# Reordering the opening: two chunks' statistics ahead of the wait for constants, one half chunk normalised on VectorE, the output matrix centred earlier

## The edit

- VectorE takes the statistics of chunks 0 and 1 before it waits for the constants, where it took those of chunk 0 alone.
- ScalarE's exponential of A_log moves behind its normalisations of chunk 1; an exponential of a constant stands in its old place. VectorE's negation of the result moves too, behind the statistics of all chunks.
- TensorE's wait for `wa` moves from before the first transpose to before the first projection.
- The last half chunk (chunk 3, b = 1) is normalised by VectorE in four `tensor_scalar` instructions, no longer by ScalarE.
- The row sums and the centring of `wout` on VectorE move from behind the four `parts` to ahead of them.

```diff
@@ ScalarE
-            act.wait_ge(s_alog, LEAD + 1)
-            nc.scalar.activation(negA[:], negA[:], ACT.Exp).then_inc(s_ea, 1)
             act.wait_ge(s_fill, LEAD + 1)
+            nc.scalar.activation(cg[:, 0:1], ones[:, 0:1], ACT.Exp)
             ch.begin(0, 0)
 
             for c in range(CH + 2):
                 for b in range(NB):
-                    if c < CH:
+                    if c < CH and (c, b) != (CH - 1, 1):
                         act.wait_ge(a_xnmr, LEAD + c * 2 + b + 1)
                         at_least(act, a_xt_ps, (c - 2) * 2 + b + 1)
                         for j in range(J):
                             last = nc.scalar.activation(xnA[:, c % 2, b, j], Xv[:, c, b, j], ACT.Identity,
                                                         bias=nmrx[:, c, b, j:j + 1], scale=rstdx[:, c, b, j:j + 1])
                         last.then_inc(a_xn, 1)
+                if c == 1:
+                    act.wait_ge(s_alog, LEAD + 1)
+                    nc.scalar.activation(negA[:], negA[:], ACT.Exp).then_inc(s_ea, 1)
@@ VectorE
             first_stats(0)
+            first_stats(1)
             dve.wait_ge(s_const, LEAD + 16 * len(CON))
             nc.vector.tensor_scalar(negA[:], negA[:], 85.0, None, ALU.min).then_inc(s_alog, 1)
             nc.vector.tensor_scalar(diagD[:], ident[:], -1.0 / D, dp[:, 0:1], ALU.add, ALU.mult)
-            dve.wait_ge(s_ea, LEAD + 1)
-            nc.vector.tensor_scalar(negA[:], negA[:], -1.0, None, ALU.mult)
             dve.wait_ge(s_wdt, LEAD + 1)
...
-            for c in range(1, CH):
+            for c in range(2, CH):
                 first_stats(c)
-            x_shift(CH - 1, 1)
-            for c in range(CH):
-                parts(c)
-            nc.vector.memset(carry[0:32], 0.0)
             do(nc.vector.tensor_reduce(wsum[:], wout[:], AX.X, ALU.add))
             for b in range(NB):
                 nc.vector.scalar_tensor_tensor(wout[:, b], wsum[:, b:b + 1].to_broadcast([P, P]), -1.0 / D, wout[:, b], ALU.mult,
                                                ALU.add)
+            x_shift(CH - 1, 1)
+            dve.wait_ge(s_ea, LEAD + 1)
+            nc.vector.tensor_scalar(negA[:], negA[:], -1.0, None, ALU.mult)
+            dve.wait_ge(a_xnmr, LEAD + 2 * CH)
+            at_least(dve, a_xt_ps, (CH - 2) * 2)
+            for j in range(J):
+                last = nc.vector.tensor_scalar(xnA[:, (CH - 1) % 2, 1, j], Xv[:, CH - 1, 1, j], rstdx[:, CH - 1, 1, j:j + 1],
+                                               nmrx[:, CH - 1, 1, j:j + 1], ALU.mult, ALU.add)
+            last.then_inc(a_xn, 1)
+            for c in range(CH):
+                parts(c)
+            nc.vector.memset(carry[0:32], 0.0)
@@ TensorE
-            pe.wait_ge(s_alog, LEAD + 2)
 
             def turn(c):
                 for b in range(NB):
-                    pe.wait_ge(a_xn, LEAD + c * 2 + b + 1)
+                    pe.wait_ge(a_xn, LEAD + (c * 2 + b + 1 if c < CH - 1 else 2 * CH))
...
             for c in range(CH + 1):
                 if c < CH:
                     turn(c)
+                if c == 1:
+                    pe.wait_ge(s_alog, LEAD + 2)
                 if c:
                     project(c - 1)
```

## The computation

```python
x = x + _layernorm(_L0_attn_ref(_layernorm(x), Wxproj, Wdt, bdt, Wxs, A_log, Wout, Dp))

def _L0_attn_ref(x, Wxproj, Wdt, bdt, Wxs, A_log, Wout, Dp):
    proj = jnp.einsum('bld,pd->blp', x, Wxproj)
    dt_part = proj[..., :dt_rank]
    B_part = proj[..., dt_rank:dt_rank + N]
    C_part = proj[..., dt_rank + N:]
    dt = jax.nn.softplus(jnp.einsum('blr,or->blo', dt_part, Wdt) + bdt)
    A = -jnp.exp(A_log)
    A_bar = jnp.exp(dt * A)
    Bx = dt * B_part * jnp.einsum('bld,nd->bln', x, Wxs)
    ...                       # h = a_t * h + bx_t, over the tokens
    hc = hs * jnp.swapaxes(C_part, 0, 1)
    y = jnp.einsum('lbn,dn->bld', hc, Wout)
    return y + Dp * x
```

## Where the time went without the edit

| | |
|---|---|
| median of 3 runs | 680.41 us (678.76 to 682.44) |
| the profiled execution's own time | 683.49 us |
| its span | 681.7 us |
| TensorE busy | 519.0 us (76%) |
| VectorE busy | 400.6 us (59%) |
| ScalarE busy | 354.5 us (52%) |
| GpSimd busy | 310.6 us (46%) |
| mean granted TensorE clock | 0.865 |
| the chain that ended last | PE 47%, DVE 21%, ACT 9%, issue 8%, POOL 7%, DMA 5% |

### Profiler output for the unedited kernel

How to read it: one execution, slowest core, us unless ns; L and a number is a source line. 1 busy time by engine, 2 the same in 40 slices (tenths; PEclk the granted TensorE clock), 3 DMA queues, 4 the chain that set the end, 5 groups by cost and what they waited for, 6 DMA issues and landing times.

```text
span 681.7 us, 13654 instructions
## 1 busy us (share of the span) xinstructions
PE 519.0 (76%) x3941; PEld 382.7 (56%) x3943; DVE 400.6 (59%) x1565; ACT 354.5 (52%) x848; POOL 310.6 (46%) x332
## 2 busy tenths in 40 slices
PE   1748646388786518888999993369999999999925
PEld 1446315356564414443343442269999999999922
DVE  4789758845332339996247878944455555544434
ACT  3823634344343236664366752546666666666623
POOL 3604300157888735541011211047677766667534
PEclk9976765589898859999799996579999999999967
DMA  8501259112333321100001011111111111111156
GB/s 198 136 0 34 66 196 391 13 42 45 48 41 44 32 66 33 32 1 1 1 1 31 17 32 31 17 29 48 47 48 49 47 47 47 49 44 51 37 188 197
DMA packets 47288, 42.24 MB, mean 62 GB/s; under 512 B 15345, under 2 KB 41322, under 8 KB 46730
## 3 DMA queue, kind: packets, MB, share of 16 engines
q1 hardware_dynamic: 31658, 25.35, 11.6%
q0 software_dynamic: 10368, 15.82, 10.4%
q10 hardware_dynamic: 5216, 0.52, 0.5%
HBM read 26.23 MB, written 15.30 MB: 61 GB/s over the span
## 4 chain that ended last, share of the span: by engine, by line
PE 47%; DVE 21%; ACT 9%; issue 8%; POOL 7%; DMA 5%; ACTq 1%; SPq 0%; DVEq 0%; POOLq 0%
PE bank L1973 19%; PE banks L1994 5%; PE bank L1994 5%; POOL sum_dram L692 4%; ACT arena L979 2%; PE bank L1887 2%; PE bank L1781 2%; POOL arena L676 2%; ACT xnf L802 2%; DVE st L1060 1%; PE bank L1920 1%; DVE arena L1384 1%; ACT row L921 1%; DVE hit L1196 1%; DMA wgu<-y_dram 1%
## 5 line engine op out<-in xcount | busy, mean ns | idle before, releaser
L1973 PE MATMUL bank<-arena 128*128 128x128 f32 x1136 | 140.4, 278 | 0.4 <-ACT arena L1034 0.4
L1973 PEld LDWEIGHTS bank<-arena 128*128 128x128 f32 x1136 | 134.2, 194 | 0.7 <-ACT arena L1034 0.7
L1590 DVE TENSOR_TENSOR arena<-arena,bank 128x512 f32<-128x512 f32 x71 | 48.8, 688 | 82.1 <-PE bank L1973 82.1
L771 POOL DMA_INDIRECT y_dram<-arena,sidx x71 | 69.9, 985 | 44.3 <-DVE arena L1595 40.7
L1020 ACT ACTIVATE arena<-wgu 128x1024 f32 x71 | 74.9, 1057 | 26.6 <-PE bank L1973 26.2
L763 POOL DMA_INDIRECT arena<-x3row_dram,gidx x71 | 68.8, 969 | 40.9 <-issue 21.0
L709 POOL TENSOR_TENSOR rstd<-ve,mhalf 128x4 f32<-128x4 f32 x23 | 24.1, 1049 | 91.7 <-DVE ve L1341 89.8
L1026 ACT ACTIVATE arena<-bank 128x512 f32<-128x512 f32 x71 | 42.4, 597 | 42.7 <-PE bank L1973 42.7
L676 POOL DMA_INDIRECT arena<-x1row_dram,idx x32 | 31.4, 982 | 43.8 <-DVE idx L1293 34.3
L692 POOL DMA_INDIRECT sum_dram<-arena,idx x28 | 44.2, 1577 | 10.8 <-issue 8.2
L979 ACT ACTIVATE arena<-bank 128x512 f32<-128x512 f32 x64 | 33.0, 602 | 23.8 <-PE bank L1887 23.8
(11 more groups left out here) (384 smaller groups left out, 1141.8 us busy)
## 6 DMA issues: line engine op xcount, KB each, us to landing
wgu<-in_wgu SPq DMA_DIRECT2D x1, 4096.0 KB, 23.5
wgu<-y_dram SPq DMA_DIRECT2D x8, 512.0 KB, 6.9
X<-in_x SPq DMA_DIRECT2D x8, 256.0 KB, 5.1
sum_dram<-zero POOLq DMA_DIRECT2D x8, 256.0 KB, 4.2
x1row_dram<-row SPq DMA_DIRECT2D x8, 256.0 KB, 2.4
w<-in_w SPq DMA_DIRECT2D x1, 2048.0 KB, 9.4
arena<-in_wd SPq DMA_DIRECT2D x1, 2048.0 KB, 14.2
acc<-sum_dram SPq DMA_DIRECT2D x8, 256.0 KB, 2.9
```

The source lines that it names most:

```text
L771: nc.gpsimd.indirect_dma_start(y_dram, bass.IndirectOffsetOnAxis(ap=sidx1[:, o.n:o.n + 1].bitcast(U32), axis=0), yr[:, o.ring], None).then ...
L1590: nc.vector.tensor_tensor(gl[:, m.pair], sgl[:, m.pair], bank[3 + m.pair][:], ALU.mult).then_inc(f_gated, 1)
L1973: last = nc.tensor.matmul(bank[first + m.pair][:, h * P:(h + 1) * P], wnow[:, m.pair, at_:at_ + P], xrT[:, m.ring], start=True, stop=True)
```

## Expected

The prediction took ScalarE, delayed by the wait for the constants, to be on the path in the first 38 us; gains of 2.2 + 1.6 + 0.9 = 4.7 us, counted as 4.5, gave 675.9 us, range 672.5 to 679.7.

## Measured

Change in run time: -0.49%.

| | before | after |
|---|---|---|
| median of 18 runs each | 682.07 us | 678.22 us |
| lowest to highest | 678.76 to 683.09 us | 676.69 to 679.93 us |
| the profiled execution's own time | 683.49 us | 679.42 us |
| its span | 681.7 us | 677.6 us |
| mean granted TensorE clock | 0.865 | 0.864 |

The ratio of after to before is 0.9951, with a 95% interval of 0.9941 to 0.9961: 3.3 us of 682, or 3.9 us by the two medians. The kernel is faster, by just under 0.5%. The median of before over 18 runs is 1.7 us above the one of the three runs that stood ahead of the prediction.

The account below looks back on a forecast made before the run.

Parts of the forecast that it names:

- a sum of 4.7 us counted as 4.5: Opening: 2.2 + 1.6 + 0.9 = 4.7 us gained; everything behind moves forward by nearly that, counted as 4.5 us.
- The likeliest class given: Whole kernel: faster by over 0.5%, chance 0.65; within 0.5% had 0.31, slower by over 0.5% had 0.04.
- statistics of chunk 1 ahead of the constants: Opening: ScalarE's sixteen normalisations end at about 16.4 instead of 18.9; less 0.2 us for the exponential, about 2.2 us gained.
- last half chunk on VectorE: Last chunk: ScalarE does four normalisations instead of eight, 1.6 us gained; VectorE does four in about 1.1 us while otherwise waiting.
- output matrix centred earlier: Before the softplus: reduction and centring, 0.94 us, leave the path for VectorE's idle time before the first projection; 0.9 us gained.
- the wait for constants: Opening: VectorE waits 1.10 us for the last constant, so ScalarE starts at 11.10 instead of about 9.75.
- The way to the other side: TensorE's granted clock, 0.865 on average, comes out 3% lower: some 9.6 us lost, time about 685 us.

## Looking back

### Why the prediction was right, and where it was not

**The outcome.** The forecast was 675.9 us within 672.5 to 679.7, for a sum of 4.7 us counted as 4.5; measured were 678.22 us against 682.07, a ratio of 0.9951 (0.9941 to 0.9961), so 3.3 us, or 3.9 us by the medians. As a ratio the forecast was 0.9934 (675.9 of 680.41), so the gain was forecast too large. The likeliest class given was faster by over 0.5%; the result lies just on the other side of that bound. About 1.7 us of the distance between 675.9 and 678.22 is the starting point, as the kernel before took 682.07 us over 18 runs and 680.41 us in the three that the forecast began from.

**The main cause.** The opening's chain up to the softplus was shortened by 3.97 us (its first instruction on VectorE starts at 33.76 instead of 37.73), and everything behind moved forward with it: 3.9 us at the search, 4.1 us at the end of the span. Read along the chain, TensorE's first projection started 2.35 us earlier (18.91 instead of 21.26), since the statistics of chunk 1 no longer stood behind the constants, but took 0.71 us longer (3.23 instead of 2.52). VectorE's two waits between its parts (by which it takes the four projections apart, one after the other), 0.46 and 1.05 us, went away, since ScalarE had one half chunk less to normalise. The 0.86 us of centring left the stretch behind the parts. That is 2.35 - 0.71 + 1.51 + 0.86 = 4.01 us, against 3.97 measured.

| step | forecast | measured on the trace | how |
|---|---|---|---|
| statistics of chunk 1 ahead of the constants | 2.2 us | 2.32 us; 2.17 us | this step alone put the softplus at 35.41 instead of 37.73; the change without it at 35.93 instead of 33.76 |
| last half chunk on VectorE | 1.6 us | 1.65 us | the change without it at 35.41; 0.19 us of it is a first projection that ended later in that execution |
| output matrix centred earlier | 0.9 us | 0.86 us | the change without it does the work between 33.95 and 34.81 |
| sum | 4.7 us | 3.97 us together | see the next point |

**The term that was missing.** The forecast took the first projection (two matmuls of 128x512, which the profile counts as four) to last as long as before the change and let VectorE's parts begin right behind its normalisation. The projection took 3.23 us where it had taken 2.52, and VectorE waited 0.51 us for it. TensorE runs at one of two rates here. Of the four entries of the projection, the first three followed each other at 0.85 us after the change (starts 18.91, 19.76, 20.62, 21.47); before it only the first did, and the last two followed at 0.43 us (starts 21.26, 22.11, 22.75, 23.18, next instruction at 23.61). The projection, reached 2.35 us sooner, fell almost whole into the slow stretch.

What TensorE did before has a part in it. With one unused matmul of 128x512 put into its idle gap ahead, the eight transposes before the projection took 1.11 us instead of 1.94 and the projection 1.88 us. The parts then began at 21.48 instead of 22.17, with no wait for TensorE, and the lead at the softplus became 4.67 us. Of these 0.70 us some 0.2 are not the projection's, since VectorE came to its normalisation 0.22 us sooner there (20.25 instead of 20.47), the constants having landed sooner. Against the change with the output matrix centred behind the parts again, where VectorE's normalisation started at 20.26 and the projection took 3.62 us, the parts began 0.88 us earlier. So it is shown that the slow first projection costs the chain 0.5 to 0.9 us, by the execution. That 4.67 us is also the forecast sum is in part chance: the projection there was quicker than the 2.52 us that the forecast took, and VectorE's normalisation, which ended 1.66 us behind it, set the start of the parts.

TensorE's own past does not settle the length. With the early statistics alone and with only the last half chunk put back on ScalarE, its instructions start within 0.01 us of each other up to the first projection, which took 2.77 us in one and 3.62 us in the other. What decides between them stays open. It bears on the table: both kernels have the softplus at 35.41, though only one centres the output matrix early, and with a projection of 3.62 us the early statistics alone would have led by about 1.5 us instead of 2.32 (an estimate, 2.32 less 0.85). The profile's granted clock reads 1.00 throughout 0 to 38 us before the change and 0 to 33 after, and doesn't show the two rates.

The Trainium skill, in "TensorE: Matmul & The Clock Gate", Part 1, says that the array idles at 1.2 GHz and reaches 2.4 GHz only once it has been kept busy, so that the default state is the throttled one. By that rule the trace agrees: 3.62 us at the slowest and 1.88 us at the fastest for the same two matmuls, a factor of 1.93, and the fast ones stood behind an extra matmul. The same page warns in its caveats on traces that the clock events recorded there have been seen to be unreliable. The 1.00 beside matmuls of half the rate would fit that, but whether a recorded event was wrong or none was recorded there is not shown.

**What delayed the old opening.** The forecast named the wait for constants. That wait, ahead of ScalarE's first normalisations, is half of it. Before the change VectorE waited 1.10 us for the last constant, and then another 1.03 us for the first product of TensorE, which started at 11.80 us with the constants in since 10.8. The constants did not hold TensorE: fourteen matmuls that needed none of them, put first in its stream, also started only at 11.81, behind two memsets that were over at 2.8 us. Its stream opens with the raising of several dozen semaphores, which the profile doesn't list; that these take the time was not tried. The change hides both waits behind the statistics of chunk 1, so that the size of the step (2.2 us forecast, 2.35 at the start of the first projection) came out right with half of the reason, which is luck.

**The work moved to VectorE is free only while the first projection is slow.** The forecast had VectorE do it while it would wait for that projection. Four normalisations there took 1.20 us instead of the 1.1 us forecast, and with the centring they fit into the wait: without the normalisation VectorE idled 2.08 us there, without the centring 0.91 us, with both 0.51 us. With the extra matmul the projection was over at 19.8 us and VectorE's normalisation at 21.45; there that work is itself on the path.

**The way to the other side.** The forecast named one way to a slower kernel, a mean granted TensorE clock 3% lower. It was 0.865 before and 0.864 after.

**What the time does not show.** Timed against the kernel before, the change without the VectorE normalisation has a ratio of 0.9953 (0.9935 to 0.9972) and without the earlier centring 0.9947 (0.9923 to 0.9971), no worse than the whole. That the two steps are worth anything in device time is thus not shown by timing; it rests on the trace, where the mark is 1.65 and 1.05 us later. Single executions drift apart behind the opening by more than that, as the next table shows. With only the statistics of chunk 1 put back behind the constants the ratio is 0.9991 (0.9976 to 1.0006), and with this step of the change alone 0.9964 (0.9941 to 0.9987): this step does show in the time.

Starts of the same instructions in one execution of each kernel, us, with the lead over the kernel before in brackets:

| kernel | softplus | search key | linear attention, first transpose of its output | end of span |
|---|---|---|---|---|
| before | 37.73 | 95.0 | 344.8 | 681.7 |
| the change | 33.76 (3.97) | 91.1 (3.9) | 340.7 (4.1) | 677.6 (4.1) |
| without early statistics | 35.93 (1.80) | 93.0 (2.0) | 340.4 (4.4) | 676.9 (4.8) |
| without VectorE's half chunk | 35.41 (2.32) | 92.1 (2.9) | 341.5 (3.3) | 678.4 (3.3) |
| without early centring | 34.81 (2.92) | 92.1 (2.9) | 339.4 (5.4) | 678.1 (3.6) |
| early statistics alone | 35.41 (2.32) | 90.9 (4.1) | 339.3 (5.5) | 674.1 (7.6) |
| the change, one extra matmul | 33.06 (4.67) | 90.1 (4.9) | 339.4 (5.4) | 674.2 (7.5) |

Where the leads jump, TensorE's rate differs. Chains of the kernel before and of the one with the early statistics alone, between 70 and 91 us (start us, us, what):

```profile
78.94 3.53 PE bank L1680 x4
...
87.04 3.53 PE bank L1680 x4
```

```profile
76.61 2.77 PE bank L1684 x4
...
83.96 2.52 PE bank L1684 x4
```

The same two groups of four entries took 3.53 and 3.53 us in one and 2.77 and 2.52 in the other, 1.77 us together, which is the jump of the lead from 2.32 to 4.1. The stretch of 292 to 345 us, by engine (bounds us, length, TensorE busy us and count, granted clock, DMA share, GB/s), of the kernel before and of the change without the early centring:

```profile
292.00:345.00 53.00, 48.07 (x424) 0.90 0.00 1
```

```profile
292.00:345.00 53.00, 47.56 (x416) 0.97 0.01 1
```

There the granted clock is 0.90 in one and 0.97 in the other, that is, more of the stretch at the upper of the two levels.

### What to carry to other kernels

Put work that needs only what has already landed ahead of a wait for something else, and look at both ends of the wait: here a wait for constants had a second wait for another engine's late start behind it, and one step hid both. When a chain is pulled forward, the matmuls in it may be reached while TensorE is still slow; take their durations from a stretch in the same state, and try one idle-time matmul ahead of them; check then which engine comes last, as the one that had time to spare may have none left. For steps of one or two microseconds in a long kernel, judge each by a mark close behind it on the trace, since a few per mille of the whole time vary with TensorE's rate in later stages.

### What the runs showed of the hardware that was not expected

- TensorE issued nothing before about 11.8 us, in any of the eight traces, though in one of them its first matmuls waited only for memsets that ended at 2.8 us.
- The same two matmuls of the first projection took 3.62 (in two kernels), 3.23, 2.93, 2.77, 2.52 or 1.88 us (in two). In two of the kernels TensorE's starts ahead of it agree within 0.01 us, and it took 3.62 and 2.77 us. The eight transposes of chunk 1 just before them took 1.94 us in every run without extra matmuls, and 1.04 to 1.11 us where extra matmuls had filled the gap ahead.
- The profile's granted clock read 1.00 in that whole stretch, beside either rate.
- One unused 128x512 matmul in an idle gap of TensorE cost nothing there (it took 1.91 us), and VectorE took up the first projection 0.69 us earlier than in the change, 0.88 us earlier than in the kernel whose VectorE was on the same schedule.
